# Stacked query blocks of a decoder layer: three transfers per half in place of six

## The chip, the cores and the metric

The kernel runs on one NeuronCore of a Trainium2 chip. The metric is the device time of one execution in microseconds (us). Every "engine" below is one of the core's five instruction streams: TensorE (PE), VectorE (DVE), ScalarE (ACT), GpSimd (POOL) and SyncE (SP), which here only issues transfers. The transfers themselves are carried out by the core's 16 DMA engines.

## What is computed

The reference is one decoder layer on x of shape (16, 256, 512) with a context of shape (16, 256, 128). It has three stages, each with a residual and a layer norm behind it:

```
x = layernorm(x + linear_attention(x))            # elu+1 features, cumulative sum, output projection
x = layernorm(x + cross_attention(x, ctx, ctx))   # 32 query heads of width 16, 8 key heads, softmax over 256 keys
x = layernorm(x + ffn(x))                         # Hadamard transform, 8-bit activations, ternary weights
```

The change lies in the cross attention. Its queries are the normalized x itself, its keys and values are the context:

```
qh = q.reshape(B, S, KV, G, D).transpose(0, 2, 3, 1, 4)      # D = 16, KV = 8, G = 4
scores = einsum('bkgsd,bktd->bkgst', qh, kh) / sqrt(D)
out = einsum('bkgst,bktd->bkgsd', softmax(scores), vh)
```

## The kernel before

**Batches.** The 16 batches run as a software pipeline. Each engine has its own written-out order of steps (`orders`), and a step carries the offset of the batch that it works on. The stages are `x_` (linear attention, and preparing queries and keys), `s_` (cross attention), `d_` and `c_` (feed-forward). In one round PE works on the cross attention of one batch, on the linear attention of the next and on the feed-forward of the one before. A round repeats every 100.4 us.

**Why the queries are stacked.** A head is only 16 wide, and the scores are wanted at float32 accuracy from bf16 matmuls. So a query is split into three bf16 parts, q0 + q1 + q2 (`qp`), a key likewise into k0 + k1 + k2, and the six products q0k0, q0k1, q0k2, q1k0, q1k1, q2k0 come from one matmul over 96 partitions: `qst` holds six blocks of 16 partitions with query parts, `kst` the matching blocks of key parts. In the kernel before, blocks 0, 3 and 5 of `qst` hold q0, blocks 1 and 4 hold q1, and block 2 holds q2. The key blocks are built on POOL in `x_prep` in columns of `kst_in` and transposed by PE (`x_kst`).

**How the queries get there.** The parts lie in SBUF with channel on partition, 128 channels (8 heads of 16) at a time, as `qp[part]` of shape [128, 4, 256]. To bring all heads onto the same 16 partitions they go through DRAM. SP writes each part to `q_dram` (`x_split`, line 410, one transfer of 256 KB for each part as soon as ACT or DVE has made it), and then reads it back in two halves of 16 heads (`x_stack`, line 401). A half takes six reads of 128 KB, one for each block: partition d of a block receives 16 runs of 512 bytes, one for each head. Each read's destination is 16 partitions.

**Who waits.** SP works through its order one step after the other: `x_fetch` (next x and next context), `x_split`, `x_stack.0`, `c_store.1`, `x_stack.1`, then the small transfers of the row maxima `s_mT` (lines 415 and 417). In `x_stack` it waits for `q_out[part]`, that is until the written part has landed, before the reads of that part. PE waits for all reads of a half (`q_stacked[h]`) before the first of its eight `s_max` steps (line 575: four matmuls of a head group against the keys), `s_max.0` for half 0 and `s_max.8` for half 1. PE's order ahead of `s_max.0` is

```
x_split-2 ... x_k.0-1 x_kst.0-2 x_k.1-1 x_kst.0-2 d_hT-3 d_hx-3 x_v.0-1 x_v.1-1 d_qx-3 s_max.0-2 s_max.1-2
```

DVE reduces each `s_max` result to a row maximum (line 1013). ACT's `x_k` (line 736 on `work`) of the next batch writes over q0 and q1, so it waits for `q_out[0]` and `q_out[1]`.

Of the kernel before, what the change touches and what calls it, by code (L numbers as in the profile page):

```python
# [5 lines left out]
ALU = mybir.AluOpType  # L6
ACT = mybir.ActivationFunctionType
F32 = mybir.dt.float32
BF16 = mybir.dt.bfloat16
# [3 lines left out]
P = 128  # L13
# [17 lines left out]
def after(eng, signal, n, k=None):  # L31

    v = signal.value(n, signal.per_batch if k is None else k)
    if v > 0:
        eng.wait_ge(signal.sem, v)


def decoder_layer(nc, x, ctx, wq, bq, wk, bk, wv, bv, wo, bo, w_gate, w_up, w_down, hadamard, identity, out):
    B, L, D = x.shape
    T, DK = ctx.shape[1:]  # L40
    F = w_gate.shape[0]
    DC, FC = D // P, F // P
    LT, TT = L // P, T // P
    HD = 16
    NH, NG = D // HD, DK // HD
# [12 lines left out]
    with ExitStack() as stack:  # L58
        def sb(name, shape, dt=F32):
            return stack.enter_context(nc.sbuf_tensor(name, shape, dt))  # L60

        def sem(name):
            return stack.enter_context(nc.semaphore(name))

        def signal(name, per_batch, unit=1, credit=0):
            return Signal(sem(name), per_batch, unit, credit)
# [32 lines left out]
        qp = [work[:, 1, 0:512].bitcast(BF16).rearrange("p (c l) -> p c l", c=DC),  # L99
              work[:, 1, 512:1024].bitcast(BF16).rearrange("p (c l) -> p c l", c=DC),  # L100
              work[:, 3, 0:512].bitcast(BF16).rearrange("p (c l) -> p c l", c=DC)]
# [10 lines left out]
        kres = sb("kres", [P, TT * NG, HD])  # L112
# [3 lines left out]
        qst = attn_mem[:, 0:4096].bitcast(BF16).rearrange("p (h l) -> p h l", h=NH)  # L116
# [33 lines left out]
        ones = r3[:, 0, 0:P]  # L150


        q_dram = nc.dram_tensor("q_dram", (2, 3, D, L), BF16, kind="Internal").ap()


        raw_sq = [attn_mem[:, 2048 * m:2048 * (m + 1)].rearrange("p (t d) -> p t d", t=DC) for m in range(4)]
# [113 lines left out]
        x_loaded = signal("x_loaded", 1, 16)  # L270
        c_loaded = signal("c_loaded", 1, 16)
        v_made = signal("v_made", 1)
        k_parts = signal("k_parts", 4)
        kst_made = [signal(f"kst_made{h}", 1) for h in range(2)]
        xT_made = signal("xT_made", 1)
        elu_made = signal("elu_made", 2)
# [7 lines left out]
        qres_made = signal("qres_made", 1)  # L284
        q1_made = signal("q1_made", 1)
        q2_made = signal("q2_made", 1)
        q_out = [signal(f"q{i}_out", 1, 16) for i in range(3)]
        q_stacked = [signal(f"q_stacked{h}", 6, 16) for h in range(2)]
        neg_max = signal("neg_max", 16)
        m0_made = [signal(f"m0_made{h}", 1) for h in range(2)]  # L290
        m1_made = [signal(f"m1_made{h}", 1) for h in range(2)]
# [62 lines left out]
        def _(sp):  # L354
# [20 lines left out]
            class Sync:  # L375
# [19 lines left out]
                def x_stack(self, n, h):  # L395

                    after(sp, exp_made, n - 1, 8 * (h + 1))
                    for part, blocks in enumerate(((0, 3, 5), (1, 4), (2,))):
                        after(sp, q_out[part], n)
                        for b in blocks:  # L400
                            sp.dma_start(qst[b * HD:(b + 1) * HD, 16 * h:16 * h + 16, :],
                                         q_dram[n % 2, part, 256 * h:256 * h + 256].rearrange("(h d) l -> d h l", d=HD))\
                                .then_inc(q_stacked[h].sem, 16)

                def x_split(self, n):
                    after(sp, q_stacked[0], n - 2)
                    after(sp, q_stacked[1], n - 2)
                    for part, ready in enumerate((q0_made, q1_made, q2_made)):
                        after(sp, ready, n)
                        sp.dma_start(q_dram[n % 2, part].rearrange("(c p) l -> p c l", p=P), qp[part])\  # L410
                            .then_inc(q_out[part].sem, 16)

                def s_mT(self, n, h):
                    after(sp, m0_made[h], n)
# [724 lines left out]
        def _(pool):  # L1139
            def copy(dst, src):  # L1140
                return nc.gpsimd.tensor_scalar(dst, src, 1.0, None, ALU.mult)
# [7 lines left out]
            class Pool:  # L1149
# [13 lines left out]
                def x_prep(self, n):  # L1163

                    after(pool, c_loaded, n)
                    after(pool, kst_made[0], n - 1)
                    after(pool, kst_made[1], n - 1)
                    c = c_in[:, :, :].rearrange("p t (g o d) -> p (t g) o d", o=1, d=HD)
                    k = kst_in[:, :, :, :].rearrange("p t g r -> p (t g) r")
                    copy(k[:, :, 0:48].rearrange("p m (b d) -> p m b d", b=3),  # L1170
                         c.broadcast_to([P, TT * NG, 3, HD])).then_inc(k_parts.sem, 1)
                    after(pool, k_parts, n, 1)
                    nc.gpsimd.tensor_tensor(kres[:, :, :], c[:, :, 0, :], k[:, :, 0:16], ALU.subtract)\
                        .then_inc(k_parts.sem, 1)
                    after(pool, k_parts, n, 2)
                    copy(k[:, :, 48:80].rearrange("p m (b d) -> p m b d", b=2),
                         kres[:, :, :].rearrange("p m (o d) -> p m o d", o=1)
                         .broadcast_to([P, TT * NG, 2, HD])).then_inc(k_parts.sem, 1)
                    after(pool, k_parts, n, 3)
                    nc.gpsimd.tensor_tensor(k[:, :, 80:96], kres[:, :, :], k[:, :, 48:64], ALU.subtract)\  # L1180
                        .then_inc(k_parts.sem, 1)

                def s_copy(self, n):
# [48 lines left out]
```

## Time and profile before

| | |
|---|---|
| device time, median of 3 runs | 1795.86 us (1795.64 to 1796.21) |
| the profiled execution | 1794.42 us, its span 1792.6 us |
| mean granted TensorE clock over the span | 0.961 |
| PE busy | 1629.8 us, 91% |
| DVE busy | 1379.0 us, 77% |
| ACT busy | 833.8 us, 47% |
| POOL busy | 186.6 us, 10% |
| SP's queue of transfers | 22.4% of 16 DMA engines |

The span is what the trace covers of that one execution; the 1.8 us beside it lie around the program. Busy shares are averages over the whole span. A matmul's end is modelled, and weight loads (PEld) overlap the matmuls (PE).

### The profile page before, as it was taken

What the parts mean: (1) busy time and instruction counts of PE and PEld (TensorE: products, weight loads), DVE (VectorE), ACT (ScalarE), POOL (GpSimd) and SP (SyncE); (2) the same over time, 40 slices, a digit from 0 to 9 for tenths busy, and PEclk for the clock granted to TensorE, in tenths of its full rate; (3) what the DMA queues carried; (4) which work ended last, traced back from release to release, by engine and by line L of the source; (5) the groups of instructions that cost most, each with busy time, mean ns of one, the idle gap of its engine ahead of it and who ended that gap; (6) DMA issues with size and microseconds to landing.
All of it is one profiled execution on the core that took longest, in us unless ns stands there. A gap on an engine that the chain in (4) does not pass through costs nothing.

```text
span 1792.6 us, 25396 instructions
## 1 busy us (share of the span) xinstructions
PE 1629.8 (91%) x10470; PEld 1006.7 (56%) x10470; DVE 1379.0 (77%) x1759; ACT 833.8 (47%) x784; POOL 186.6 (10%) x154
## 2 busy tenths in 40 slices
PE   7776699999999999999999999999999999996855
PEld 5443465655656565655656565655656565653534
DVE  3776897878869697878869697878879697877746
ACT  1134336363554545463544546463645536453623
POOL 0402502001020202010010202010010202010000
PEclk9886699999999999999999999999999999997978
DMA  5432220404050311404040311304040401304000
GB/s 206 64 99 106 38 19 19 63 19 62 2 80 1 62 19 30 52 20 62 2 80 1 71 11 33 48 19 63 9 73 1 74 8 40 42 7 60 7 6 12
DMA packets 100122, 75.73 MB, mean 42 GB/s; under 512 B 6044, under 2 KB 85148, under 8 KB 99496
## 3 DMA queue, kind: packets, MB, share of 16 engines
q1 hardware_dynamic: 100008, 74.10, 22.4%
q8 instruction: 84, 1.38, 0.3%
q14 instruction: 30, 0.25, 0.1%
HBM read 52.58 MB, written 20.97 MB: 41 GB/s over the span
## 4 chain that ended last, share of the span: by engine, by line
PE 81%; DVE 9%; ACT 7%; issue 2%; DMA 1%; SPq 0%; POOL 0%; POOLq 0%; ACTq 0%; DVEq 0%
PE psum L658 11%; PE psum L508 11%; PE psum L685 7%; PE psum L702 6%; PE psum L532 6%; PE psum L554 6%; PE psum L609 6%; PE psum L596 5%; PE psum L575 5%; ACT ffn_mem L733 3%; PE psum L677 3%; PE psum L638 2%; PE psum L542 2%; ACT qdT L733 2%; PE psum L694 2%
## 5 line engine op out<-in xcount | busy, mean ns | idle before, releaser
L736 ACT ACTIVATE attn_mem<-psum 128x1024 f32<-128x1024 f32 x256 | 254.8, 1023 | 137.3 <-PE psum L609 135.3
L1013 DVE TENSOR_REDUCE mneg<-psum 128x4 f32<-128x1024 f32 x256 | 303.6, 1218 | 14.1 <-PE psum L575 13.7
L733 ACT ACTIVATE ffn_mem<-psum 128x1024 f32<-128x1024 f32 x160 | 160.4, 1023 | 245.6 <-PE psum L677 100.6
L1144 POOL TENSOR_TENSOR grstd<-gvare,neg_half 128x1 f32<-128x1 f32 x32 | 18.2, 568 | 1376.3 <-DVE gvare L912 1376.3
L575 PE MATMUL psum<-kst,attn_mem 96*128 96x256 bf16 x1024 | 152.2, 277 | 7.6 <-DMA attn_mem<-q_dram 3.0
L609 PE MATMUL psum<-attn_mem,kst 98*128 98x512 bf16 x512 | 150.2, 390 | 7.6 <-ACT ffn_mem L733 2.9
L824 ACT ACTIVATE ffn_mem<-psum,sc 128x1024 f32<-128x1024 f32 x64 | 71.4, 1115 | 183.3 <-PE psum L658 183.1
L1105 DVE TENSOR_TENSOR ffn_mem<-ffn_mem 128x1024 f32<-128x1024 f32 x128 | 150.4, 1215 | 0.6
L685 PE MATMUL psum<-had,ffn_mem 128*128 128x128 f32 x1024 | 129.2, 280 | 16.5 <-ACT ffn_mem L733 16.5
L596 PE MATMUL psum<-attn_mem,vpad 128*32 128x256 f32 x2048 | 141.1, 394 | 3.3 <-ACT attn_mem L736 3.3
L685 PEld LDWEIGHTS psum<-had,ffn_mem 128*128 128x128 f32 x1024 | 121.9, 194 | 30.0 <-issue 18.1
L575 PEld LDWEIGHTS psum<-kst,attn_mem 96*128 96x128 bf16 x1024 | 99.0, 99 | 56.8 <-issue 10.8
L658 PE MATMUL psum<-gateT,qd 128*128 128x512 fp8e4 x512 | 122.7, 383 | 3.7 <-DVE ffn_mem L1086 2.5
L702 PE MATMUL psum<-downT,qdT 128*128 128x512 fp8e4 x512 | 117.4, 383 | 7.5 <-ACT qdT L733 7.5
L658 PE MATMUL psum<-upT,qd 128*128 128x512 fp8e4 x512 | 122.7, 383 | 0.1
L532 PE MATMUL psum<-work,wT_q 128*128 128x256 f32 x512 | 120.0, 379 | 0.0
L508 PE MATMUL psum<-wT_k,work 128*128 128x512 f32 x256 | 119.7, 612 | 0.0
L508 PE MATMUL psum<-wT_v,work 128*128 128x512 f32 x256 | 115.1, 592 | 0.0
L554 PE MATMUL psum<-wT_o,work 128*128 128x512 f32 x256 | 115.0, 592 | 0.0
L1086 DVE SCALAR_TENSOR_TENSOR ffn_mem<-psum,sc,ffn_mem 128x1024 f32<-128x1024 f32 x64 | 81.9, 1280 | 24.5 <-ACT ffn_mem L824 15.9
L532 PEld LDWEIGHTS psum<-work,wT_q 128*128 128x128 f32 x512 | 92.3, 190 | 14.3 <-issue 0.3
L596 PEld LDWEIGHTS psum<-attn_mem,vpad 128*32 128x32 f32 x2048 | 55.8, 111 | 70.9 <-issue 29.0
(152 smaller groups left out, 2501.7 us busy)
## 6 DMA issues: line engine op xcount, KB each, us to landing
attn_mem<-q_dram SPq DMA_DIRECT2D x192, 128.0 KB, 6.7
q_dram<-work SPq DMA_DIRECT2D x48, 256.0 KB, 2.8
x_in<-in_x SPq DMA_DIRECT2D x16, 512.0 KB, 3.9
out<-r SPq DMA_DIRECT2D x32, 256.0 KB, 3.6
ffn_mem<-in_L_ffn_w_gate SPq DMA_DIRECT2D x1, 4096.0 KB, 21.6
ffn_mem<-in_L_ffn_w_up SPq DMA_DIRECT2D x1, 4096.0 KB, 13.9
ffn_mem<-in_L_ffn_w_down SPq DMA_DIRECT2D x1, 4096.0 KB, 13.9
c_in<-in_ctx SPq DMA_DIRECT2D x16, 128.0 KB, 2.2
```

Of the source, the lines that this page charges most:

```text
L508: last = mm(o, xT[:, c, t * P:(t + 1) * P], wT[w][:, c, :], start=False, stop=c == DC - 1)
L532: last = mm(o, wT["q"][:, c, e * P:(e + 1) * P], xT[:, c, :], start=False, stop=c == DC - 1)
L554: last = mm(o, phiq[:, c, t * P:(t + 1) * P], wT["o"][:, c, :], start=False, stop=c == DC - 1)
L575: last = mm(region(f"max{u}")[:, i * T:(i + 1) * T], qst[0:KR, GQ * g + i, t * P:(t + 1) * P], kst[0:KR, g, :], start=True, stop=True)
L596: last = mm(region(u)[32 * h:32 * h + 32, 0:L], vpad[:, t, g, :], prob[:, g % 2, t, h * L:(h + 1) * L], start=t == 0, stop=t == TT - 1, sk ...
L609: last = mm(region(v)[:, h * L:(h + 2) * L], kst[0:KM, g, t * P:(t + 1) * P], qst[0:KM, GQ * g + h:GQ * g + h + 2, :], start=True, stop=True)
L658: last = mm(region(u)[:, k * 512:(k + 1) * 512], qxT[:, c, t * P:(t + 1) * P], w[:, c, f0:f0 + 512], start=c == 0, stop=c == DC - 1)
L685: last = mm(region(u)[:, c * P:(c + 1) * P], dT[:, 8 * k + c, :], had[:, :], start=True, stop=True)
L702: last = mm(region(u)[:, 0:D], qdT[:, c, :], downT[:, c, :], start=c == 0, stop=c == FC - 1)
L733: return nc.scalar.activation(dst, src, ACT.Copy)
L736: return nc.scalar.activation(dst, src, ACT.Exp, **kw)
L1013: nc.vector.tensor_reduce(mneg[:, h, t, GQ * g:GQ * (g + 1)], region(f"max{u}").rearrange("p (h t) -> p h t", h=GQ), AX_X, ALU.max, negate ...
```

## The change

Three things change together.

1. The layout of `q_dram`. Before it was (channel, position), so that the 16 heads of one d lay 8 KB apart. Now it is (d, head, position): all heads of one d lie behind each other. Each part is now written by four transfers of 64 KB (one for each group of 128 channels) where it was one of 256 KB. Each has a destination of 8 heads by 16 d by 256 positions.
2. The reads. Equal query parts now lie in neighbouring blocks: blocks 0, 1, 2 hold q0, blocks 3, 4 hold q1, block 5 holds q2. One transfer fills all blocks of a part: its source is repeated 3, 2 or 1 times by a leading dimension of step 0 ahead of the 16 d, and a run is 16 heads by 256 positions of bf16, 8 KB. A half takes three reads (384, 256 and 128 KB) where it took six of 128 KB.
3. The key blocks on POOL follow the new order: k0 in blocks 0, 3, 5, k1 in 1, 4 and k2 in 2. The copy of k0 into three blocks becomes two copies (two blocks, and one).

```
-        q_dram = nc.dram_tensor("q_dram", (2, 3, D, L), BF16, kind="Internal").ap()
+        q_dram = nc.dram_tensor("q_dram", (2, 3, HD, NH, L), BF16, kind="Internal").ap()
...
-        k_parts = signal("k_parts", 4)
+        k_parts = signal("k_parts", 5)
...
-        q_out = [signal(f"q{i}_out", 1, 16) for i in range(3)]
-        q_stacked = [signal(f"q_stacked{h}", 6, 16) for h in range(2)]
+        q_out = [signal(f"q{i}_out", DC, 16) for i in range(3)]
+        q_stacked = [signal(f"q_stacked{h}", 3, 16) for h in range(2)]
...
                     after(sp, exp_made, n - 1, 8 * (h + 1))
-                    for part, blocks in enumerate(((0, 3, 5), (1, 4), (2,))):
+                    for part, (first, blocks) in enumerate(((0, 3), (3, 2), (5, 1))):
                         after(sp, q_out[part], n)
-                        for b in blocks:
-                            sp.dma_start(qst[b * HD:(b + 1) * HD, 16 * h:16 * h + 16, :],
-                                         q_dram[n % 2, part, 256 * h:256 * h + 256].rearrange("(h d) l -> d h l", d=HD))\
-                                .then_inc(q_stacked[h].sem, 16)
+                        src = q_dram[n % 2, part, :, 16 * h:16 * h + 16, :].rearrange("(o d) h l -> o d (h l)", o=1)
+                        sp.dma_start(qst[first * HD:(first + blocks) * HD, 16 * h:16 * h + 16, :],
+                                     src.broadcast_to([blocks, HD, 16 * L])).then_inc(q_stacked[h].sem, 16)
...
                         after(sp, ready, n)
-                        sp.dma_start(q_dram[n % 2, part].rearrange("(c p) l -> p c l", p=P), qp[part])\
-                            .then_inc(q_out[part].sem, 16)
+                        for c in range(DC):
+                            sp.dma_start(q_dram[n % 2, part, :, 8 * c:8 * c + 8, :].rearrange("d h l -> h d l"),
+                                         qp[part][:, c, :]).then_inc(q_out[part].sem, 16)
...
-                    copy(k[:, :, 0:48].rearrange("p m (b d) -> p m b d", b=3),
-                         c.broadcast_to([P, TT * NG, 3, HD])).then_inc(k_parts.sem, 1)
+                    blocks = k[:, :, 0:96].rearrange("p m (b d) -> p m b d", b=6)
+                    copy(blocks[:, :, 0:4:3, :], c.broadcast_to([P, TT * NG, 2, HD])).then_inc(k_parts.sem, 1)
+                    copy(blocks[:, :, 5, :], c[:, :, 0, :]).then_inc(k_parts.sem, 1)
```

The two later steps of `x_prep` (k1 into blocks 1 and 4, k2 into block 2) keep their kind and size.

## Rows read from the trace of the kernel before

**Rows 1.** The page: busy time by engine, and the chain that ended last

```profile
PE 1629.8 (91%) x10470; PEld 1006.7 (56%) x10470; DVE 1379.0 (77%) x1759; ACT 833.8 (47%) x784; POOL 186.6 (10%) x154
...
PE 81%; DVE 9%; ACT 7%; issue 2%; DMA 1%; SPq 0%; POOL 0%; POOLq 0%; ACTq 0%; DVEq 0%
```

**Rows 2.** Line 575 over the whole span: what its idle time waited for

```profile
  DMA attn_mem<-q_dram: 6.9, 2
  DVE work L970: 3.9, 14
```

**Rows 3.** The chain that ended last, 900 to 1035 us: start, us, piece

```profile
929.88 0.45 PE psum L648 x8
930.33 1.48 PE psum L575 x12
...
954.14 0.44 PE psum L575 x4
...
956.35 1.29 DVE ffn_mem L1086
```

**Rows 4.** Timeline of one round: start, us, engine, line; in brackets idle time and releaser

```profile
915.56 4.00 SPq L410 DMA_DIRECT2D q_dram<-work  x3
...
917.95 1.22 DVE L1008 TENSOR_TENSOR work<-work 128x1024 bf16<-128x1024 f32 x1
...
919.66 3.02 SPq L401 DMA_DIRECT2D attn_mem<-q_dram  x6
920.31 1.11 ACT L736 ACTIVATE work<-psum,neg_one 128x1024 f32<-128x1024 f32 x1
```

**Rows 5.** Transfers on q_dram issued at 919.2, and the last two reads of half 0

```profile
L410 SPq DMA_DIRECT2D q_dram<-work x1: 360/360/360, 919.2 to 919.2; - x1
...
DMA to landing us min/median/max: 2.9/2.9/2.9
...
L401 SPq DMA_DIRECT2D attn_mem<-q_dram x2: 447/447/447, 921.7 to 922.2; - x2
...
DMA to landing us min/median/max: 6.7/7.1/7.4
```

**Rows 6.** The DMA view: all packets; the row maxima's transfers, KB each, us to landing

```profile
DMA packets 100122, 75.73 MB, mean 42 GB/s; under 512 B 6044, under 2 KB 85148, under 8 KB 99496
...
q8 instruction: 84, 1.38, 0.3%
...
attn_mem<-mp SPq DMA_DIRECT2D x64, 8.0 KB, 1.8
```

**Rows 7.** Windows (clock, DMA share, GB/s last): load of w_down, then reads of half 0

```profile
164.00:166.00 2.00, 2.00 (x17) 0.60 (x16) 0.00 (x0) 1.51 (x2) 0.00 (x0) 0.50 1.01 430
...
923.00:924.00 1.00, 1.00 (x4) 0.46 (x3) 0.33 (x1) 0.64 (x1) 0.00 (x0) 1.00 1.16 107
```

**Rows 8.** Timeline of the first and of the last batch: stores, and first s_max

```profile
65.56 10.42 SPq L410 DMA_DIRECT2D q_dram<-work  x3
...
85.89 1.05 PE L575 MATMUL psum<-kst,attn_mem 96*128 96x256 bf16 x8 [3.03 <-DMA attn_mem<-q_dram]
...
1614.67 7.55 SPq L410 DMA_DIRECT2D q_dram<-work  x3
...
1633.90 2.73 PE L575 MATMUL psum<-kst,attn_mem 96*128 96x256 bf16 x12
```

**Rows 9.** Windows around the first batch's wait: PE busy second, clock third from last

```profile
84.00:86.00 2.00, 0.12 (x1) 0.11 (x2) 0.29 (x1) 0.00 (x0) 2.00 (x1) 1.00 1.27 98
86.00:88.00 2.00, 2.00 (x20) 1.91 (x19) 1.47 (x2) 0.00 (x0) 1.14 (x1) 0.70 1.27 112
88.00:90.00 2.00, 2.00 (x14) 1.49 (x12) 1.37 (x2) 1.33 (x1) 0.00 (x0) 0.50 1.26 107
```

**Rows 10.** Timeline of one round: POOL's key blocks, and its idle time behind them

```profile
903.35 2.14 POOL L1141 TENSOR_SCALAR kst_in<-c_in 128x768 bf16<-128x768 f32 x1
...
913.24 0.72 POOL L1144 TENSOR_TENSOR frstd<-fvare,neg_half 128x2 f32<-128x2 f32 x1 [4.01 <-DVE fvare L912]
```

More of the change, by code:

```diff
@@ L1174, in x_prep @@
                         .then_inc(k_parts.sem, 1)
-                    after(pool, k_parts, n, 2)
-                    copy(k[:, :, 48:80].rearrange("p m (b d) -> p m b d", b=2),
-                         kres[:, :, :].rearrange("p m (o d) -> p m o d", o=1)
+                    after(pool, k_parts, n, 3)
+                    copy(blocks[:, :, 1:5:3, :], kres[:, :, :].rearrange("p m (o d) -> p m o d", o=1)
                          .broadcast_to([P, TT * NG, 2, HD])).then_inc(k_parts.sem, 1)
-                    after(pool, k_parts, n, 3)
-                    nc.gpsimd.tensor_tensor(k[:, :, 80:96], kres[:, :, :], k[:, :, 48:64], ALU.subtract)\
+                    after(pool, k_parts, n, 4)
+                    nc.gpsimd.tensor_tensor(k[:, :, 32:48], kres[:, :, :], k[:, :, 16:32], ALU.subtract)\
                         .then_inc(k_parts.sem, 1)
```

## The prediction

> **What bounds the kernel now.** I read the page first, for who is busy and what the last chain is made of [rows 1]: PE is busy 91% of the span and makes 81% of the chain that ended last, DVE 9%, ACT 7%, transfers 1%. So a transfer counts only where it makes PE wait. Next I asked what the matmuls that read the stacked queries wait for [rows 2]: over the whole span only 6.9 us, two waits (one PE row and one weight-load row of the same event), fall on the reads of `q_dram`. In the other batches the reads are in time, and making them cheaper buys nothing there. What they have to spare is the question. The chain of one round [rows 3] goes from the last transposes at 929.88 to `s_max.0` at 930.33 and stays on PE until 956.35, where a DVE step follows. The timeline [rows 4] and the landing times [rows 5] give the other side. I count from the issue of the first store of q2, at 919.2: call it T. The last of the six reads of half 0 is issued at 922.2 and takes 7.4 us to land, so at 929.6 = T + 10.4. The chain wants it at 930.3 = T + 11.1. The cover is 0.7 us in each of the 14 middle batches. Half 1 is wanted at 954.14 [rows 3], some 24 us later, and has cover.
>
> So the change is decided by one number: when is half 0 complete, counted from T?
>
> **The stores.** SP issued three stores and now issues twelve, at 0.36 us for the one at T [rows 5] and about 0.45 us each, from issue to issue, where several follow one another (3.02 us for six reads, 0.50 each, bounds it above [rows 4]). q0 and q1 have time: eight issues from 915.56 end at 919.2, about when DVE has q2 (917.95 + 1.22 [rows 4]). Those of q2 are on the path: 4 x 0.45 = 1.8 us, so the reads begin at T + 1.8 where they began at T + 0.5 [rows 4]. ACT's `x_k` at 920.31 [rows 4] waits for q1 to land. The last q1 store is issued at 918.8 and lands 2.6 to 2.9 us later, at 921.5, so ACT runs 1.2 us late. The copies and the DVE steps behind it feed the transposes at 929.88, 0.9 us of which are cover by the timeline; nothing of it reaches PE before the wait below does, and I price it at nothing, at most 0.3 us a batch if the cover is gone.
>
> **POOL.** One copy of 768 columns (2.14 us) becomes one of 512 and one of 256, some 0.7 us more. POOL then idles 4.01 us before it has to work for DVE [rows 10], so this costs nothing in the middle batches. In the first it can delay the next context's load and the store of q0 behind it on SP, but q2 sets the end there too, ten us later [rows 8].
>
> **The reads: on how many engines?** The old transfers all have a leading dimension of 16 or more on both sides. The new ones lead with the repetition, 3 or 2. The trace has transfers with a leading repetition: the four bias loads (`b.broadcast_to([3, D])`). The code makes 4 + 2 + 4 + 3 transfers and 23 a batch, 381 in all. No run of data is under 512 bytes, so the packets under 512 bytes are marks of completion. With 16 a transfer they would be 6096; the trace has 6044 [rows 6]. That is 377 x 16 + 4 x 3 exactly: a transfer with a leading 3 runs on three engines. I take three engines for the q0 read, two for q1, and 16 for q2, whose leading 1 drops out; a store, with eight heads in front, gets eight engines, which at 64 KB is the same 8 KB for each as a 128 KB transfer on 16 and hidden but for its landing. [...]
>
> **What an engine moves.** While w_down is loaded in runs of 8 KB the DMA share is 1.01 and 430 GB/s move [rows 7]: 430 / 16 / 1.01 = 26.6 GB/s for an engine. A block of 128 KB on one engine then takes 4.93 us, and 8 KB 0.31. A nearly empty transfer lands after 1.8 us [rows 6], which I take for start and receipt together. I assume that the engine that carries the first block of q0 also carries the first of q1: the end of half 0 is T + 1.8 + 1.8 + 2 x 4.93 + 0.31 = T + 13.8. This is the lower value for three engines, 2.7 us after the need. The third read waits for q2's four stores (T + 1.35 + 2.9 = T + 4.3), which is hidden behind the others.
>
> **What the destination takes.** The old reads write 16 partitions each and move 107 GB/s at a share of 1.16, where the load of 128 partitions moved 430 [rows 7]. [...] Three engines now write 16 partitions each, in lockstep, one partition after another. If blocks 0 and 2 lie on the same paths, engines 1 and 3 halve each other: 256 KB through one path, 9.86 us, then one block of q1, 4.93. The end becomes T + 3.6 + 9.86 + 4.93 + 0.31 = T + 18.7, 7.6 us after the need. No row tells which partitions share. [...] Between the two ends, 13.8 and 18.7 below, I take sharing between blocks 0 and 2 as the likelier, since the nearest row for a write to few partitions is the one of 107 GB/s. [...]
>
> **What a wait of 7.6 us does behind it.** Nothing absorbs it: all that PE does after is in its order, and DVE has just finished the linear attention's product and its next step is the maximum of `s_max.0`. Idle PE also loses its clock. [...] DVE's reductions beside it hide little, so I add 1.5; twice as long a stretch would be 3. Each of the 14 middle batches then pays 9.1 us. In the first batch the reads land when PE takes them, 85.9, and q2's store is issued at 75.6 (65.56 + 10.42 - 0.36), T + 10.3: it pays 18.7 - 10.3 = 8.4 and its clock is low already. In the last, T = 1621.9 (1614.67 + 7.55 - 0.36) and `s_max.0` starts at 1633.9 [rows 8]: 18.7 - 12.0 = 6.7.
>
> Half 1 stays covered: it follows on the same engines by 15.1 us and lands at T + 33.8 = 953, against a need of 954.14 + 9.1.
>
> **The sum.** 14 x 9.1 + 8.4 + 6.7 = 142.5 us on the profiled execution's 1794.4 (span 1792.6 and 1.8 around it) is 1936.9. The median of the runs stands 1.4 us above that execution: **1938.3 us**, 8% slower.
>
> **Rivals.**
> - *Three engines, no shared path.* The q0 read goes at full rate on all three. 14 x 2.7 + (13.8 - 10.3) + (13.8 - 12.0) = 43.1, that is 1839 us, and up to 21 more if the clock also falls after 2.7 us of waiting. For it: no row shows the sharing. Against it: the 107 GB/s.
> - *The transfers are spread over 16 engines anyway* (the destination leads with 48 and 32, and the hardware might go by it). The 768 KB of a half take 7.3 us at the old 107 GB/s and 3.7 at twice that, so half 0 is complete between T + 7.3 and T + 10.9, in time either way. Only the first batch waited before, and gains 0 to 3 us there: 1795.9 less 2, **1794 us, no change to be measured**. It decides as soon as the three reads together take less than 7.5 us on the engines. Against it: the count of 6044.
> - *An engine alone is slower than 26.6 GB/s.* Instruction loads, 1.38 MB in 84 packets at 0.3% of 16 x 1792.6 us [rows 6], run at 16 GB/s. Then the 15.1 us become 25.1 and half 0 lands at T + 28.7: 17.6 us late and 1.5 of clock in 14 batches, some 35 in the other two, 2098 us. Against it: those packets compete with others.
> - *Only the stores decide.* With 16 engines at 107 GB/s, half 0 has 0.2 us to spare; each 0.1 us more for a store's issue moves it by 0.4. At 0.6 us an issue that is 0.4 us late in 16 batches, 1802 us. No row has a store at over 0.5, and I count it with the last case but one below.
>
> **How the numbers follow.** Three engines with a shared path 0.45; three engines without 0.25; spread over 16 0.15; a slow lone engine 0.05; something between the first two, or slower by the stores or for a reason not seen, 0.07; faster for such a reason 0.03. The likeliest case alone spans 1902 (no clock loss, 14 x 1.5 less, and 1 us less of start and receipt) to 1959 (twice the clock loss), and I widen it to 1975 for a low clock in the first and last batch. The range must hold the second case too: 1820 to 1985. It leaves out no change and the slow lone engine. A measurement of this kernel tells about 0.2% from no change. Faster 0.03, same 0.15, slower 0.82.
>
> **What the next profile would show.** The marks of completion tell the engines outright. A batch has 12 stores, six reads and eight other transfers: with 8, with 3 + 2 + 16 a half and with 16 engines that is 96 + 42 + 128 = 266, times 16, and 156 outside the batches, 4412. All on 16 engines would be 6812. With few engines the DMA share falls to about 2 to 3 of 16 while GB/s stay under 80, for some 15 us after each round's q2. `s_max.0` then shows a wait on `attn_mem<-q_dram` of about 7.6 us in each batch, and the granted clock falls to 0.5 behind it. A wait of about 2.7 us says no shared path; no wait says 16 engines. The median landing time of line 401's transfers would be near 13 us for the first and 16 for the second read, against 6.7 before. The prediction is wrong if half 0 lands before T + 11, or if PE's wait is there but the round grows by less than it.

## The result, and the profile after

The changed kernel takes 1983.59 us (median of 3, 1981.56 to 1988.39) against 1795.86: a ratio of 1.1048 (95% interval 1.1032 to 1.1063). The direction and the mechanism are those of the forecast; 1938.3 was 45 us too low, and the value lies just inside the range.

The page of the changed kernel, as in [rows 1], with the DMA line of [rows 6]:

```profile
PE 1667.6 (84%) x10423; PEld 1021.4 (52%) x10470; DVE 1382.9 (70%) x1759; ACT 833.4 (42%) x784; POOL 188.9 (10%) x170
...
DMA packets 52411, 75.73 MB, mean 38 GB/s; under 512 B 4412, under 2 KB 34364, under 8 KB 48712
...
PE 42%; DVE 14%; DMA 14%; issue 10%; POOL 7%; ACT 7%; SPq 5%; POOLq 0%; ACTq 0%; DVEq 0%
```

The work of DVE, ACT and POOL is what it was. Transfers had 1% of the last chain and now have 14%, SP's issuing had nothing and has 5%. The marks of completion are 4412, exactly the count forecast for eight engines a store and 3 + 2 + 16 engines for the reads of a half. In the trace's record of single packets they are packets of 4 bytes, 4412 here and 6044 before, and no other packet on SP's queue is under 512 bytes. While PE waits (1031 to 1037 us), three packets of 8 KB run side by side.

Line 575 over the whole span, as in [rows 2], and who waited for the transfers on `q_dram`:

```profile
  DMA attn_mem<-q_dram: 285.8, 32
...
  PEld psum L575: 144.7, 16
  PE psum L575: 141.2, 16
  ACT work L736: 25.6, 14
```

PE waits in all 16 batches, 141.2 us in sum, where it waited in one. ACT's `x_k` now waits for the stores of q0 and q1 too, 1.8 us a batch.

One round on the timeline, as in [rows 4]:

```profile
1014.10 7.45 SPq L410 DMA_DIRECT2D q_dram<-work  x12
...
1016.50 1.22 DVE L1008 TENSOR_TENSOR work<-work 128x1024 bf16<-128x1024 f32 x1
...
1020.76 1.11 ACT L736 ACTIVATE work<-psum,neg_one 128x1024 f32<-128x1024 f32 x1 [1.75 <-DMA q_dram<-work]
...
1021.65 1.91 SPq L401 DMA_DIRECT2D attn_mem<-q_dram  x3
...
1029.04 0.62 PE L648 MATMUL psum<-ident,qd 128*128 128x128 bf16 x8 [0.56 <-DVE work L964]
...
1037.92 2.74 PE L575 MATMUL psum<-kst,attn_mem 96*128 96x256 bf16 x12 [8.27 <-DMA attn_mem<-q_dram]
...
1040.46 3.58 PE L658 MATMUL psum<-gateT,qd 128*128 128x512 fp8e4 x8
...
1064.47 0.60 PE L575 MATMUL psum<-kst,attn_mem 96*128 96x256 bf16 x4
```

Read it from the top. DVE has q2 at 1017.72, which is T here (before, the first store of q2 was issued at that same moment, 919.2; now SP gets to it later). SP is still busy with the twelve stores and begins the reads at 1021.65, T + 3.9. `s_max.0` starts at 1037.92, T + 20.2. Ahead of it PE has waited 0.56 us for a result that the late ACT step delays, and 8.27 us for half 0. Behind it the eight gate matmuls take 3.58 us where the same eight take 1.89 at full clock later on. From `s_max.0` to `s_max.8` it is 26.55 us, against 954.14 - 930.33 = 23.8 [rows 3]: 2.7 us more.

The chain of the same round, start and duration, shows how it comes to POOL's 7% and SP's 5%:

```profile
1007.83 3.92 issue
...
1011.78 0.72 POOL frstd L1144
1012.51 1.04 POOL vpad L1141
...
1013.62 0.38 SPq L373
...
1014.10 0.67 SPq L410
...
1020.98 2.18 DMA q_dram<-work
...
1023.18 14.70 DMA attn_mem<-q_dram
...
1037.92 2.74 PE psum L575 x12
```

The twelve stores begin right behind the load of the next context (L373). That load stands ahead of them on SP and waits until POOL has copied the old context into `vpad`. DVE reads q0 already from 1011.62, so its stores could have gone 2 us earlier. Runs 11 and 12 test this link.

The windows of that round, columns as in [rows 7]:

```profile
1031.00:1033.00 2.00, 0.00 (x0) 0.00 (x0) 0.00 (x0) 0.00 (x0) 0.00 (x0) 1.00 0.18 57
1033.00:1035.00 2.00, 0.00 (x0) 0.00 (x0) 0.00 (x0) 0.00 (x0) 0.00 (x0) 0.66 0.20 81
1040.00:1042.00 2.00, 2.00 (x8) 0.91 (x6) 2.00 (x3) 0.00 (x0) 0.00 (x0) 0.50 0.13 53
1042.00:1044.00 2.00, 2.00 (x7) 0.72 (x6) 0.49 (x1) 0.00 (x0) 0.00 (x0) 0.53 0.13 53
```

While everything waits, 57 GB/s move at 18% of 16 engines: 2.9 engines are busy, at 20 GB/s each. Then 81 GB/s move at 20%: three engines at 25 GB/s each, near the 26.6 of the load of w_down. The granted clock goes from 1.00 to 0.50 within the wait and stays there for 6 us after it.

**Where the time went.** The load of the next context marks the rounds:

```profile
223.80 0.37 SPq L373 DMA_DIRECT2D c_in<-in_ctx  x1
...
1689.47 0.38 SPq L373 DMA_DIRECT2D c_in<-in_ctx  x1
```

Before, the same two issues stood at 212.18 and 1517.50. So 11.6 us were lost up to the first, (1465.67 - 1305.32) / 13 = 12.3 us in each of 13 rounds, and 17.2 us behind the last: 189.2 us of span.

### The profile page after: what moved, and what is told of

It is laid out like the page before. It is cut to its first block, busy times and chain, and to the rows that moved or that the text cites. A ratio compares the mean times of both kernels' runs of the same rounds, so it can differ in the third digit from the quotient of the medians.

```text
span 1981.8 us, 25413 instructions
## 1 busy us (share of the span) xinstructions
PE 1667.6 (84%) x10423; PEld 1021.4 (52%) x10470; DVE 1382.9 (70%) x1759; ACT 833.4 (42%) x784; POOL 188.9 (10%) x170
## 2 busy tenths in 40 slices
DMA packets 52411, 75.73 MB, mean 38 GB/s; under 512 B 4412, under 2 KB 34364, under 8 KB 48712
## 4 chain that ended last, share of the span: by engine, by line
PE 42%; DVE 14%; DMA 14%; issue 10%; POOL 7%; ACT 7%; SPq 5%; POOLq 0%; ACTq 0%; DVEq 0%
DMA attn_mem<-q_dram 12%; PE psum L658 11%; PE psum L554 6%; PE psum L532 6%; PE psum L575 5%; SPq L410 5%; DVE mneg L1013 4%; PE psum L685 3%; POOL kst_in L1141 3%; ACT ffn_mem L845 3%; ACT ffn_mem L733 3%; PE psum L609 2%; PE psum L677 2%; PE psum L542 2%; DMA q_dram<-work 2%
## 5 line engine op out<-in xcount | busy, mean ns | idle before, releaser
L575 PE MATMUL psum<-kst,attn_mem 96*128 96x256 bf16 x1024 | 169.4, 304 | 145.8 <-DMA attn_mem<-q_dram 141.2
L575 PEld LDWEIGHTS psum<-kst,attn_mem 96*128 96x128 bf16 x1024 | 108.3, 108 | 203.7 <-DMA attn_mem<-q_dram 144.7
L658 PE MATMUL psum<-gateT,qd 128*128 128x512 fp8e4 x512 | 144.2, 433 | 3.7 <-DVE ffn_mem L1086 2.5
```

What stands on the lines that cost most here:

```text
L575: last = mm(region(f"max{u}")[:, i * T:(i + 1) * T], qst[0:KR, GQ * g + i, t * P:(t + 1) * P], kst[0:KR, g, :], start=True, stop=True)
L658: last = mm(region(u)[:, k * 512:(k + 1) * 512], qxT[:, c, t * P:(t + 1) * P], w[:, c, f0:f0 + 512], start=c == 0, stop=c == DC - 1)
```

## The experiments

**1. One read for each block.** Everything as changed, but the reads of a part are separate again, each of 128 KB in runs of 8 KB.

```
+                        src = q_dram[n % 2, part, :, 16 * h:16 * h + 16, :].rearrange("d h l -> d (h l)")
+                        for b in range(first, first + blocks):
+                            sp.dma_start(qst[b * HD:(b + 1) * HD, 16 * h:16 * h + 16, :],
+                                         src).then_inc(q_stacked[h].sem, 16)
```

> The changed kernel with one read for each block (six of 128 KB a half, 8 KB runs, 16 engines each); stores, block order and POOL as changed. If the few engines of the merged reads are the cause, nearly all of the loss goes. What stays is the price of the twelve stores: SP begins the reads at 1021.65 in the changed round; if six reads then take the 9.95 us from first issue to last landing that they took before, half 0 lands at 1031.6, 2.3 to 2.9 us after PE wants it, a round of about 103.5 to 104.5 us and some 1845 to 1860 us in all. If runs of 8 KB land faster than runs of 512 bytes (twice the 107 GB/s), half 0 is in time and only the late ACT step stays: 1800 to 1810 us. If the stores were the main cause, it stays above 1900. Marks of completion: 12 x 8 + 12 x 16 + 8 x 16 = 416 a batch, 6812 in all.

Measured: 1807.43 us, ratio 1.0063 (1.0046 to 1.008), and 6812 packets of 4 bytes on SP's queue, as counted. 176 of the 188 us are gone. The round shows why the rest is small:

```profile
1028.37 7.46 SPq L411 DMA_DIRECT2D q_dram<-work  x12
...
1035.93 2.71 SPq L402 DMA_DIRECT2D attn_mem<-q_dram  x6
```

```profile
1043.39 0.62 PE L649 MATMUL psum<-ident,qd 128*128 128x128 bf16 x8 [0.65 <-DVE work L965]
1043.85 1.48 PE L576 MATMUL psum<-kst,attn_mem 96*128 96x256 bf16 x12
```

The last read, issued at 1038.2, lands 5.5 us later, at 1043.7, just ahead of `s_max.0` at 1043.85. The 9.95 us of the old six reads became 7.8, so runs of 8 KB do help, and half 0 is in time although it starts late. What stays is for the most part the 0.65 us for the late ACT step. The run lands in the lower of the two values expected with the few-engine theory. The stores alone were not the main cause.

**2. q0 in the upper blocks.**

```
-                    for part, (first, blocks) in enumerate(((0, 3), (3, 2), (5, 1))):
+                    for part, (first, blocks) in enumerate(((3, 3), (0, 2), (2, 1))):
```

(and the key blocks k0 in 0, 3, 2 and k2 in 5 to match).

> The changed kernel with the blocks in another order: q0 in blocks 3, 4, 5 (partitions 48 to 95), q1 in blocks 0, 1, q2 in block 2; the key blocks follow. Engines, bytes and number of transfers are the same. [...] No sharing by partition (the slow packets come from reading the same DRAM rows three times over): the time stays at 1984 us.

Measured: 1942.7 us, ratio 1.0819 (1.0795 to 1.0844): 41 us back. If two of the engines shared a path in the changed kernel and none does here, q0's packets were to take 0.31 us in place of about 0.61 and PE's wait to fall from 8.3 us to about 3.4, so that 79 to 114 us come back, by the author's estimate from the changed kernel's trace. The rate during the wait and the wait itself:

```profile
1008.00:1010.00 2.00, 0.00 (x0) 0.00 (x0) 0.00 (x0) 0.00 (x0) 0.00 (x0) 1.00 0.20 83
...
1013.26 2.74 PE L575 MATMUL psum<-kst,attn_mem 96*128 96x256 bf16 x12 [6.54 <-DMA attn_mem<-q_dram]
```

At the same place in the round where 57 GB/s moved, 83 do, with the same three engines. Only the partitions differ, so the sharing is real: two of the three engines halved each other when the three wrote partitions 0 to 47 at once. The two traces' records of single packets of 8 KB say it directly: in this part of the wait two of the three that run side by side take 0.62 us and the third 0.31 in the changed kernel, and all three take 0.31 in run 2. That the slow packets come from reading the same DRAM rows three times over falls with it, for run 2 still reads them so. Which two share, the trace does not tell. In run 8 two engines write blocks 0 and 1 side by side at 53 GB/s in packets of 0.31 us, so those two do not, and block 2 (partitions 32 to 47) is one of the pair. Blocks 3 to 5 (partitions 48 to 95) do not slow each other. Nothing more was measured of which partitions share.

But from the first read's issue to `s_max.0` it is 14.4 us in the mean of twelve middle rounds (14.55 in this one, from 998.71) against 16.7 in the changed kernel (16.27 in the round shown above, one of its shortest): sharing costs 2.3 us of landing, not 4.9. PE's waits over the middle rounds, in us, times and longest, say the same, 8.8 us each in the changed kernel and 6.4 in run 2:

```profile
PE psum L575 <- DMA attn_mem<-q_dram: 105.6, 12, 9.2
```

```profile
PE psum L575 <- DMA attn_mem<-q_dram: 83.5, 13, 6.9
```

Without sharing the forecast's formula gives 1.8 + 2 x 4.93 + 0.31 = 12.0, so 2.5 us of the 14.4 come from elsewhere.

**3. Only the read of q1 taken apart**, into two reads of 16 partitions; q0 stays merged.

> The changed kernel with only the read of q1 taken apart into two reads of 128 KB on 16 engines each; q0 stays one read of 384 KB. If q1's two-engine read stands behind q0's on the same engines, it costs 4.95 us at the end of the row: PE's wait falls from 8.3 us to about 4, the round by 4.3 to 6 us, 1890 to 1915 us in all. If q1's read ran on other engines than q0's, it was done before q0's and nothing changes: 1984 us. Marks of completion: 12 x 8 + 2 x (3 + 16 + 16 + 16) + 128 = 326 a batch, 5372 in all.

Measured: 1945.61 us, ratio 1.0836 (1.0814 to 1.0857), and 5372 marks under 512 bytes, as counted. 38 us are back, where 69 to 94 were expected. Landing takes 14.6 us from the first issue, in the mean of twelve middle rounds, in place of 16.7. That fits a read of q1 that stood in the row behind q0's; run 8 shows it plainly. The gain is 2.1 of the 4.95 us expected. The 16-engine reads that replace it run beside q0's read: from 1007 to 1008 us the DMA share is 1.35 and 188 GB/s move, 9 GB/s for an engine where a lone one moves 25. How much of the missing gain this explains was not measured.

**4. The wait filled with matmuls**, whose results are overwritten.

```
+                    if u == 0:
+                        for i in range(34):
+                            mm(region("max0")[:, 0:512], ident16[:, :], brow[:, :], start=True, stop=True)
```

> The changed kernel with 34 extra matmuls (ident16 by brow, 128x512 bf16, 0.216 us each at full clock, 7.3 us) written to the region of s_max.0 ahead of its wait for the reads; their results are overwritten. They fill the wait and leave it as long as it is. If the clock's fall is worth its own share, the granted clock stays 1.0 in every round, the 2.7 us between s_max.0 and the first x_q matmul come back, and the time falls by 14 x 2.7 = 38 us to about 1945. If DVE bounds that stretch anyway, the time stays at 1984 us, and if the extra matmuls end after the reads land it grows.

Measured: 1947.86 us, ratio 1.0848 (1.0826 to 1.087). The added matmuls start 0.216 us apart, as expected. With 34 matmuls more in each batch the kernel is 36 us faster, nearly the 38 expected. The mean granted clock rises from 0.925 to 0.963; between 224 and 1763 us it stays at 1.00 but for one stretch behind 1018 us. The clock's fall is a cost of its own, 2.5 us a round (the load of the next context stands at 223.08 and 1656.24 here), and DVE does not hide it.

**5 and 6. Three stores in place of twelve**, with the merged reads (5) and with six reads (6). Both write a part in one transfer:

```
-                        for c in range(DC):
-                            sp.dma_start(q_dram[n % 2, part, :, 8 * c:8 * c + 8, :].rearrange("d h l -> h d l"),
-                                         qp[part][:, c, :]).then_inc(q_out[part].sem, 16)
+                        sp.dma_start(q_dram[n % 2, part].rearrange("d (c h) l -> h d c l", c=DC),
+                                     qp[part]).then_inc(q_out[part].sem, 16)
```

> The changed kernel with each query part written by one transfer of 256 KB again (destination h, d, c, l; eight heads in front, so eight engines), three stores a batch in place of twelve; the merged reads as changed. If the 0.62 us that SP spends on each store is a price per transfer, q2's store is issued when DVE has made it and the reads start 3.3 us earlier: PE's wait falls from 8.3 us to about 5, the late ACT step goes, a round is about 108 us in place of 112.6, some 1905 to 1915 us in all. If the time goes by the piece written (a four-dimensional destination costs four times as much), nothing is won: 1984 us.

> Three stores and six reads a half, but in the new DRAM layout with runs of 8 KB: what is left of the change once both of its costs are undone. If few-engine reads and the number of stores are the whole loss, it is at the kernel before: 1794 to 1797 us, half 0 in time in every middle batch, and the first batch's wait of 3 us a little shorter. If runs of 8 KB or the eight-engine stores cost by themselves, it stays at 1800 us or above.

Measured: 1923.74 us (ratio 1.0711, 1.0668 to 1.0754) and 1798.92 us (ratio 1.0022, 1.0013 to 1.0031). The marks of completion are 3260 and 5660, that is (24 + 42 + 128) x 16 + 156 and (24 + 192 + 128) x 16 + 156: each store runs on eight engines. With merged reads the three stores give back 60 us, and a round is 107.6 us. In the mean of twelve middle rounds the reads start 2.9 us earlier (1.1 us after DVE has q2, in place of 4.1), and the landing takes 15.0 us in place of 16.7; why the landing is shorter is not shown. Its two executions took 1916.41 and 1931.07 us, so that the 60 stand for 53 to 67; both lie above the 1905 to 1915 expected. With both mended the kernel is about 0.2% above the one before, between the two values expected, and a round takes 100.64 us against 100.41. ACT still waits for q1's store, 22.8 us in 15 batches; I put that down to the eight engines, which run 12 refutes. The first batch's wait did not shrink (3.63 us against 3.03 [rows 8]).

**7. The kernel before with twelve stores**, in the old layout, each on 16 engines.

```
+                        for c in range(DC):
+                            sp.dma_start(q_dram[n % 2, part, P * c:P * (c + 1), :], qp[part][:, c, :])\
+                                .then_inc(q_out[part].sem, 16)
```

> The kernel before with each store cut into its four groups of 128 channels, twelve stores a batch on 16 engines each, in the old layout; reads as before. At 0.62 us a store, as in the changed kernel, the reads start 3.5 us later than before and half 0 lands 2.8 us after PE wants it; the ACT step is late too: a round 3.5 us longer, some 1845 us. If a store on 16 engines takes SP only the 0.40 us of before, the reads start 1.3 us later, 0.6 us too late: 1800 to 1810 us. The difference tells whether 0.62 us belongs to the count or to the eight engines and the strided destination.

Measured: 1800.32 us, ratio 1.0024 (1.0013 to 1.0034), the lower of the two values expected. The marks of completion are 8348, that is (192 + 192 + 128) x 16 + 156: 16 engines a store. A round's stores:

```profile
718.67 5.62 SPq L411 DMA_DIRECT2D q_dram<-work  x12
```

5.62 / 12 = 0.47 us a store on 16 engines, 7.45 / 12 = 0.62 in the changed kernel. The issue alone, without the gap to the next one, takes 0.43 and 0.57 us (medians), and for a store of 256 KB 0.41 before and 0.63 on eight engines in run 6. So of the changed kernel's 0.62 us a store has 0.47 in either form, and the form (eight engines, strided destination) adds 0.15; which of these two attributes does it was not separated.

**8. Half 1 after half 0**, with q0 in the upper blocks. `x_stack.1` first waits until half 0 has landed.

> The changed kernel with q0 in blocks 3, 4, 5 (no path shared inside its read), and with the reads of half 1 issued only when half 0 has landed. Half 0 took 14.6 us from the first read's issue to s_max.0 in the run without the late half 1; two blocks and 8 KB on one engine and 1.8 us for start and receipt would be 12.0. If the missing 2.6 us are contention with half 1's transfers, PE's wait falls from 6.5 us to about 4 and the time from 1943 to about 1900 us. If they come from the half's own 16-engine read of q2 and the output store in between, nothing changes: about 1940 us.

Measured: 1933.96 us, ratio 1.0768 (1.0747 to 1.0788). Landing takes 13.8 us (776.28 to 790.10, and in the mean of twelve middle rounds), 0.6 less than in run 2, and 9 us come back in all, where 43 would have meant the whole of what is missing. So half 1's transfers explain a quarter of the missing 2.5 us, and the time is near the other value expected. With half 1 out of the way the trace shows where the rest goes:

```profile
777.50:778.00 0.50, 0.50 (x2) 0.19 (x1) 0.00 (x0) 0.50 (x1) 0.00 (x0) 1.00 0.00 0
780.00:781.00 1.00, 1.00 (x4) 0.52 (x3) 0.50 (x4) 0.69 (x1) 0.00 (x0) 1.00 0.75 236
785.00:787.00 2.00, 0.00 (x0) 0.00 (x0) 0.01 (x1) 0.42 (x1) 0.00 (x0) 1.00 0.13 53
```

By the trace's record of single packets, the first of q0's read begins 1.8 us after its issue, at 778.09, and PE goes on 0.65 us after the last, at 789.45: start and receipt take 2.5 us together, not 1.8. Between the two an engine moves 33 packets of 8 KB, 10.3 us at 0.31, and needs 11.4: while q2's read and the output store run on the other engines (236 GB/s), single packets of q0 take up to 0.88 us. That is 0.7 and about 1 us; with the 0.6 of half 1 it leaves 0.2. From 785 us on two engines are busy, 0.13 of 16, at 53 GB/s: this is q1's read, which begins only when q0's is over.

**9. Each part stored once for each block**, so that a read of 48 or 32 partitions has no repeated source.

```
+                        for b in range(first, first + blocks):
+                            sp.dma_start(q_dram[n % 2, b].rearrange("d (c h) l -> h d c l", c=DC),
+                                         qp[part]).then_inc(q_out[part].sem, 16)
...
+                        src = q_dram[n % 2, first:first + blocks, :, 16 * h:16 * h + 16, :].rearrange("b d h l -> (b d) (h l)")
+                        sp.dma_start(qst[first * HD:(first + blocks) * HD, 16 * h:16 * h + 16, :],
+                                     src).then_inc(q_stacked[h].sem, 16)
```

> The reads stay as in the changed kernel, three a half with 48, 32 and 16 partitions and runs of 8 KB, but the source is no longer repeated: each part is written to DRAM once for each of its blocks (3 + 2 + 1 stores of 256 KB a batch), so the reads lead with 48 and 32 rows and should run on 16 engines. If the leading repetition, and not the merged read, is the fault, half 0 lands some 6 to 8 us after q2's store, PE waits in no middle batch, and the time is that of the kernel before: 1793 to 1799 us; marks of completion 6 x 8 + 6 x 16 + 8 x 16 = 272 a batch, 4508 in all. If a read into 48 partitions with runs of 8 KB is slow by itself, PE still waits several us a batch and the time is above 1850.

Measured: 1901.99 us, ratio 1.059 (1.0573 to 1.0607). The time missed the expectation, but the profile shows that the reads ran as expected:

```profile
DMA packets 77082, 88.30 MB, mean 46 GB/s; under 512 B 4508, under 2 KB 59036, under 8 KB 73384
```

```profile
755.20 8.34 SPq L411 DMA_DIRECT2D q_dram<-work  x6
...
766.37 1.12 ACT L737 ACTIVATE work<-psum,neg_one 128x1024 f32<-128x1024 f32 x1 [6.26 <-DMA q_dram<-work]
```

```profile
774.63 1.03 PE L649 MATMUL psum<-ident,qd 128*128 128x128 bf16 x8 [5.07 <-DVE work L965]
775.46 2.76 PE L576 MATMUL psum<-kst,attn_mem 96*128 96x256 bf16 x12
```

There are 4508 marks, so the merged reads ran on 16 engines. In this round the three reads of half 0 land 5.4, 4.7 and 3.2 us after their issues, the last at 771.8, and `s_max.0` at 775.46 has no wait for them. (Had PE not been held up before it, it would have wanted them at 770.4 and waited 1.4 us, because each read follows its late store.) The wait moved: five stores of 256 KB ahead of `x_k`, eight engines each, keep q0 and q1 busy, and ACT waits 6.26 us. SP is held as well: its six stores take it 8.34 us, 1.4 each, where three such stores took 0.63 each in run 6. ACT's delay goes over the feed-forward's scale and DVE's queue to PE, which idles 5.07 us one step earlier. The leading repetition is the fault of the merged reads; this way around it puts the same bytes on the stores.

**10. Three mendings at once, the repetition kept**: upper blocks, three stores, late half 1.

> The changed kernel with three mendings at once, the repeated source kept: q0 in blocks 3, 4, 5, three stores in place of twelve, and half 1's reads after half 0 has landed. By the single runs: the stores gave back 60 us, the order of blocks 41, the late half 1 some 9. If they add, 1984 - 110 = 1874 us; the wait of PE a round about 2 us. If they overlap (all shorten one wait, and the clock comes back only once), the sum is less: about 1890. Anything above 1900 means that the first read's start is bound by something that none of them touches.

Measured: 1890.25 us, ratio 1.0525 (1.0504 to 1.0547), a round of 106.5 us. They overlap, as the second value had it: 5% stay, and PE still waits 3.8 us a round (45.5 us in 12).

**11 and 12. The load of the next context behind the reads**, in the changed kernel (11), and with three stores and six reads (12). The order on SP is all that differs:

```
-            "sp": """c_store.0-3 t_load.2-2 t_load.0-1 x_fetch x_split-1 x_stack.0-1 c_store.1-3 x_stack.1-1 s_mT.0-1 t_load.1-1
+            "sp": """c_store.0-3 t_load.2-2 t_load.0-1 x_fetch x_split-1 x_stack.0-1 c_store.1-3 x_stack.1-1 c_fetch s_mT.0-1 t_load.1-1
...
                     load_x(n)
+
+                def c_fetch(self, n):
                     after(sp, k_parts, n - 1)
```

> The changed kernel, twelve stores and merged reads as they are, but the load of the next context, which stands ahead of the twelve stores in SP's order and waits for POOL's last reader of the old context, goes behind the reads of half 1. In the round from 1014 us SP begins the stores at 1014.10, right behind that load (1013.62), though DVE has used q0 from 1011.62 on. If the late release by POOL costs time, the four stores of q0 are issued while SP would have waited, those of q1 begin when q1 is made (about 3.8 us before q2) and end 1.3 us before q2, and those of q2 begin with q2: the reads start 2.5 us after q2 in place of 3.9. That is 1.4 us in each of about 15 batches, 21 us: 1962, between 1955 and 1968, and ACT waits for no store. With the rival, that the stores of q2 and the engines they share set the start of the reads and the order on SP does nothing, it stays within 0.3% of 1983.6. If the context's transfer now collides with the reads of a half, it is slower than 1984.

> Three stores, six reads of runs of 8 KB, and the load of the next context behind the reads of half 1. With the load ahead, this form took 1.0022 of the kernel before, a round 100.64 us against 100.41, and ACT waited 1.3 us for the store of q1. If that wait comes from SP, which issues q0's and q1's stores late behind the context's load, q1's store goes up to 0.6 us earlier (0.63 us an issue), ACT waits 0.7 us or less, and a round comes down to 100.3 to 100.5: a ratio of 0.998 to 1.001, about 1795. With the rival, that the eight engines' 256 KB set it, ACT's wait stays above 1.1 us and the ratio at 1.002. A gain beyond 0.5% is expected by neither, since PE waits for nothing else at this place.

Measured: 1961.46 us (ratio 1.0926, 1.0911 to 1.0941) and 1797.43 us (ratio 1.001, 1.0001 to 1.0019). Run 11 first, one round and who waited for `q_dram`:

```profile
1004.15 1.22 DVE L1010 TENSOR_TENSOR work<-work 128x1024 bf16<-128x1024 f32 x1
...
1007.88 3.92 SPq L403 DMA_DIRECT2D attn_mem<-q_dram  x3
```

```profile
  PEld psum L577: 135.9, 16
  PE psum L577: 132.4, 16
```

DVE has q2 at 1005.37 and the reads begin at 1007.88, T + 2.5 = 4 x 0.62, as expected. ACT is gone from the list, where it had 25.6 us in 14 batches, and a round is 111.06 us in place of 112.74. The 22 us are those of the expectation (21), so the queue on SP is a cause with a size. In run 12 ACT waits once (4.4 us) in place of 15 times, a round takes 100.5 us, and the kernel is 0.1% from the one before; its interval overlaps that of run 6, so that a gain in time over run 6 is not shown. Of waits on `q_dram` there remain PE's, 6.3 us in two batches against 3.0 in one [rows 8].

## Why the prediction was right, and where its sizes were off

The steps, in its order.

- **What bounds.** Right. The cover of half 0 was small, and every transfer that lands later than T + 11.1 is paid for by PE, in every batch.
- **The stores, 1.8 us on the path.** Too low: this is the first term mis-sized. It took 0.45 us for an issue and had q0's and q1's eight stores end as q2 is ready. An issue takes 0.62, so the eight end at 1019.1, 1.4 us after T, and the last four take 2.5: the reads start at T + 3.9. Run 7 gives the size with 16 engines (0.47). The forecast took the start of the stores, T - 3.6, as given; it is set by the context's load ahead of them on SP, and run 11 gives the 1.4 us back by the order alone, 22 us. The rival "only the stores decide" is refuted by run 1: with all twelve stores at 0.62 the time is 1807.
- **ACT's late step, priced at nothing.** Wrong in size, and without consequence here. ACT waits 1.8 us a batch and PE 0.56 to 0.65 us behind it, by a chain that the prediction named and took as covered. But PE would otherwise wait that much longer for half 0. Only where half 0 is in time, as in run 1, is it paid for: a round there is 101.4 us. Run 11 takes it away, by the order on SP.
- **POOL.** Right that the added copy is hidden. The two copies take 2.31 us where the one took 2.14 [rows 10], not 0.7 more, and POOL then idles 3.95 us. What was overlooked is POOL's next copy, of the context into `vpad`: the forecast saw only in the first batch that the context's load can hold the stores, and it does so in the middle ones.
- **Three, two and 16 engines.** Right to the mark, 4412. Run 9 shows that it is the repetition in front: without it the same reads ran on 16 engines (4508) and landed 3.2 to 5.4 us after their issues.
- **q1's block behind q0's on one engine.** Right, by run 3 and above all by run 8, where two engines go on alone once q0's read is over. Further, while PE waits no more than three engines are busy (17 to 20% of 16 in windows of 2 us), where separate engines would have made five.
- **Shared paths, 4.93 us.** Right in kind (57 against 83 GB/s), 2.3 us in size. When the forecast was made no row showed the term of 9.86 us for 256 KB through one path; the runs show two packets of 8 KB in 0.62 us side by side, 26 GB/s for the two together. The forecast chose it by the 107 GB/s of the old reads. That the partitions written to set that rate was not shown: in run 1, with runs of 8 KB, 139 and 123 GB/s move while the reads run (1038 to 1040 and 1040 to 1042 us). Of the blocks it named, only block 2 is shown to share. From first issue to `s_max.0` the formula gave 16.9 us and 16.7 were measured in the mean of twelve rounds. That is luck, for two errors cancel: sharing cost 2.6 us less, and something else 2.5 us more. Run 8 divides the latter: 0.6 for half 1's transfers, 0.7 because start and receipt take 2.5 us where 1.8 was taken from the transfers of the row maxima, about 1 because the transfers beside it slow q0's packets, and 0.2 left over. Sharing costs less than was forecast at least in part because q0's packets take 0.5 to 0.9 us while those other transfers run, in run 2 as well, where nothing is shared.
- **Nothing absorbs the wait, and the clock falls.** Right. The clock's share is the second term mis-sized: 1.5 us was taken from the first batch of the kernel before, where a wait of 3.03 us [rows 8] is followed by a granted clock of 0.70 and then 0.50 [rows 9], 3.2 us at half clock, 1.6 us of work; after a wait of 8 to 9 us it stays at 0.50 for 6 us of work and costs 2.7 (2.5 came back in run 4).
- **The sum.** A round grew by 12.3 us, where 9.1 was forecast: 8.75 for PE's wait on the reads (113.7 us in 13 rounds), 0.65 for its wait just ahead of that, together 9.4 for the late landing where 7.6 was forecast; 2.7 for the clock (1.5); and 0.2 not assigned. The first batch cost 11.6 (8.4), the end 17.2 where 9.1 + 6.7 = 15.8 was forecast. Together 189.2 against 142.5. Over 14 rounds the late landing (1.8 us, by the stores' late start) and the clock (1.2 us) make 42 of the 47 us between them.
- **The range.** That 1983.59 lies inside 1820 to 1985 is luck too. The likeliest case spanned 1902 to 1959, widened to 1975, and the measured time is above that; the ten us from there to 1985 had no term of their own.

The rivals: "spread over 16 engines anyway" fell with the 4412. "No shared path" fell with run 2. "A lone engine is slower" fell with the window at 81 GB/s on 20% of the engines, 25 GB/s each.

## What to carry to other kernels

Before merging transfers, look at the dimension that comes first on either side: a source repeated two or three times in front made a transfer run on two or three engines, and here three transfers took 17 us where six took 8. Count the marks of completion in the profile; here 6044 of them told, before the change was built, that a transfer with a leading 3 runs on three engines, and 4412 confirmed it for the reads of q0. Look also at what stands ahead of the added issues on their queue: a load whose data are first read 100 us later (1013.62 to 1114.21) held the stores, and moving it gave 22 us. And a saving in DMA time is worth nothing while nobody waits for it, whereas the same transfers made late are paid for twice, once as PE's wait and once as PE's clock.

## What the runs showed of the hardware that was not expected

- SP spends longer on a transfer to fewer engines with a strided destination: 0.62 us against 0.47 from issue to issue for the same 64 KB, and 0.63 against 0.41 for the issue of 256 KB. Six such stores of 256 KB in a row took 8.34 us (run 9).
- Runs of 8 KB into 16 partitions landed a half in 7.8 us, runs of 512 bytes in 9.95, with 16 engines both times (5.5 and 7.4 us after the issue of the last read).
- 34 needless matmuls a batch made a waiting kernel 36 us faster (run 4), with the mean granted clock up from 0.925 to 0.963.
- Of three engines that write partitions 0 to 47 at once, 16 each, two together move what one does (57 against 83 GB/s for the three), yet moving the blocks apart shortened the landing by only 2.3 us.
- A read of a few engines needed 1.8 us from its issue to its first packet and another 0.65 from its last packet to PE's next matmul (run 8), where a nearly empty transfer landed after 1.8 us in all [rows 6].
